# Routing lists split over more tiles, and the first rows turned inside the last attention step

**Trace summary.** The page is one execution under the profiler, slowest core; times in us unless marked ns, Lnnn a source line. Parts: engine busy times, 40 slices in busy tenths (PEclk is TensorE's granted clock), DMA queues, the critical chain, the costliest instruction groups (busy, mean ns, idle before and its releaser), DMA issues.

```text
span 255.9 us, 4975 instructions
## 1 busy us (share of the span) xinstructions
PE 200.4 (78%) x1264; PEld 174.2 (68%) x1264; DVE 164.0 (64%) x567; ACT 128.8 (50%) x356; POOL 140.9 (55%) x147
## 2 busy tenths in 40 slices
PE   8668799999888886949688866899999999980000
PEld 8557699879777786937566655788888889870000
DVE  5856977887777785775976962556565656530392
ACT  2332445544643134344436542676767676752095
POOL 1077052643546558103676778766666666675590
PEclk9999999999999799977999999999999999998555
DMA  6964458538255112143123455553433231110996
GB/s 225 378 253 166 117 177 278 144 149 282 81 186 167 48 56 74 44 106 104 62 85 103 167 168 162 154 152 96 110 96 97 82 98 43 58 49 2 369 400 214
DMA packets 20298, 37.11 MB, mean 145 GB/s; under 512 B 3245, under 2 KB 11696, under 8 KB 20272
## 3 DMA queue, kind: packets, MB, share of 16 engines
q1 hardware_dynamic: 16864, 28.36, 35.2%
q0 software_dynamic: 3408, 8.45, 9.1%
HBM read 25.06 MB, written 12.65 MB: 147 GB/s over the span
## 4 chain that ended last, share of the span: by engine, by line
issue 27%; PE 24%; POOL 21%; DVE 18%; ACT 5%; DMA 2%; POOLq 0%; ACTq 0%; DVEq 0%; SPq 0%
POOL y_dram L1073 13%; PE p_c L449 4%; POOL rows_dram L1037 3%; ACT x_rows L1010 3%; PE p_y L494 3%; PE p_s L476 3%; PE p_a L517 3%; PE p_v L433 2%; PE p_v L406 2%; PE p_r L528 2%; PE p_t L508 2%; DVE back L809 2%; DMA w_hi<-y_dram 1%; DVE st L645 1%; PE p_t L458 1%
## 5 line engine op out<-in xcount | busy, mean ns | idle before, releaser
L1037 POOL DMA_INDIRECT rows_dram<-x_rows,dest_idx x32 | 32.8, 1026 | 29.4 <-DVEq L722 20.8
L855 DVE TENSOR_TENSOR parts<-p_y,parts 128x256 fp32r<-128x256 f32 x39 | 16.5, 424 | 30.4 <-ACT parts L978 27.0
L543 PE MATMUL p_c<-w_hi,parts 128*128 x104 | 35.2, 420 | 0.0
L1053 POOL TENSOR_TENSOR w_lo<-keep,w_hi 128x1536 fp32r<-128x1536 f32 x6 | 20.6, 3439 | 12.0 <-ACT x_rows L946 12.0
L569 PE MATMUL p_y<-const,keep 128*128 128x128 f32 x78 | 15.9, 286 | 14.0 <-DVE parts L855 5.3
L1047 POOL TENSOR_TENSOR space<-back 128x512 f32<-128x512 f32 x8 | 10.1, 1268 | 27.8 <-DVE back L809 27.8
L569 PEld LDWEIGHTS p_y<-const,keep 128*128 128x128 f32 x78 | 9.1, 144 | 16.1 <-issue 10.5
L543 PEld LDWEIGHTS p_c<-w_hi,parts 128*128 128x128 f32 x104 | 18.0, 192 | 2.7
L543 PE MATMUL p_v<-w_hi,parts 128*128 x52 | 18.3, 435 | 0.0
L543 PE MATMUL p_s<-w_hi,parts 128*128 x80 | 17.7, 303 | 0.2 <-issue 0.2
L984 ACT ACTIVATE cs<-p_c 128x256 f32<-128x256 f32 x26 | 10.0, 384 | 15.4 <-PE p_c L543 7.0
(11 more groups left out here) (156 smaller groups left out, 545.1 us busy)
## 6 DMA issues: line engine op xcount, KB each, us to landing
keep<-in_weights SPq DMA_DIRECT2D x8, 768.0 KB, 6.2
keep<-rows_dram SPq DMA_DIRECT2D x39, 129.5 KB
w_hi<-y_dram SPq DMA_DIRECT2D x8, 512.0 KB, 6.5
space<-in_xT SPq DMA_DIRECT2D x8, 256.0 KB, 3.5
keep<-in_x SPq DMA_DIRECT2D x8, 256.0 KB, 4.2
space<-in_ctxT SPq DMA_DIRECT2D x8, 256.0 KB, 3.8
space<-in_ctxt SPq DMA_DIRECT2D x8, 256.0 KB, 2.8
out<-x_rows SPq DMA_DIRECT2D x8, 256.0 KB, 2.6
```

The lines of the kernel that those rows point to most:

```text
L543: last = nc.tensor.matmul(dst, lhs[:, k, :], w[:].rearrange("p e n -> p (e n)")[:, bass.ds(start + col + k * width, width)], start=(n == 0 ...
L855: nc.vector.tensor_tensor(xs_lo[(k + 1) % RING], p_xt, xs_hi[(k + 1) % RING].bitcast(F32), ALU.subtract).then_inc(xlo_ok, 1)
L1037: nc.gpsimd.indirect_dma_start(rows_dram, bass.IndirectOffsetOnAxis(ap=dest_idx[:, c, b:b + 1], axis=0), x2_rows[:, b, :], None, bounds_ch ...
L1053: nc.gpsimd.tensor_tensor(w_lo[:, i, :], w_in[s], w_hi[:, i, :].bitcast(F32), ALU.subtract).then_inc(lo_ok, 1)
```

**Starting point.**

| what | value |
|---|---|
| time, median of 3 runs | 264.06 us (263.16 to 264.85) |
| the profiled execution's own time | 257.75 us |
| its span in the profile | 255.9 us |
| TensorE busy | 200.4 us, 78% |
| VectorE busy | 164.0 us, 64% |
| ScalarE busy | 128.8 us, 50% |
| GpSimd busy | 140.9 us, 55% |
| TensorE busy from 108.00 to 121.60 us, where the expert tiles begin | 10.09 of 13.60 us, granted clock 0.75 |
| the same from 121.60 to 134.00 us | 9.34 of 12.40 us, granted clock 1.00 |
| the same from 134.00 to 146.00 us | 9.83 of 12.00 us, granted clock 1.00 |
| the same from 146.00 to 165.00 us | 13.54 of 19.00 us, granted clock 1.00 |
| the same from 165.00 to 230.00 us | 64.29 of 65.00 us, granted clock 1.00 |

**Reference program.**

```python
def reference(x, ctx_1024, ...):
    x = _layernorm(x + _L0_attn_ref(x, L0_attn_Wk, L0_attn_Wv, L0_attn_Wo, L0_attn_freqs), axis=-1)
    x = _layernorm(x + _L0_xattn_ref(x, ctx_1024, ctx_1024), axis=-1)
    x = _layernorm(x + _L0_ffn_ref(x, L0_ffn_router_w, L0_ffn_up_proj, L0_ffn_down_proj), axis=-1)
    return x

# _L0_attn_ref: v = x @ Wv.T; cumsum(v * rotors) over tokens; times conj(rotors), real part; @ Wo.T
# _L0_xattn_ref: scores of x against the context, times a decay matrix, each row divided by
#                max(|row sum|, 1); the result times the context

def _L0_ffn_ref(x, router_w, up_proj, down_proj):          # E = 8, TOP_K = 2
    logits = jnp.einsum('nh,eh->ne', xt, router_w)
    probs = jax.nn.softmax(logits, axis=-1)
    scores, expert_idx = jax.lax.top_k(probs, TOP_K)
    scores = scores / jnp.sum(scores, axis=-1, keepdims=True)
    gate = jnp.zeros((N, E), dtype=xt.dtype).at[jnp.arange(N)[:, None], expert_idx].add(scores)
    h = jnp.einsum('nh,ehd->end', xt, up_proj)
    hidden = jax.nn.silu(h[..., :D]) * h[..., D:]
    out_e = jnp.einsum('end,edh->enh', hidden, down_proj)
    return jnp.einsum('ne,enh->nh', gate, out_e).reshape(B, T, H)
```

**Modification.** Four things are altered. The list of the first phase is made in step 8, right behind its count, instead of in step 9. The rows of the first expert tile are turned by TensorE and copied by ScalarE inside step 9. The choice of experts for the third group (both rounds, and the mark) moves from step 9 and from ahead of the tiles into tile 0, between the low part of tile 1's rows and the silu product of tile 0. The counts and lists of the second and third phase, which stood in tiles 1, 2 and 7, 8, are halved and stand in tiles 1, 2, 5, 6 and 7 to 10.

```diff
--- before.py
+++ after.py
@@ -434,6 +434,13 @@
                                             start=(k == 0), stop=(k == KC - 1))
                 return last
 
+            def turn_rows(k):
+
+                pe.wait_ge(xs_ok[k % XS], 16 * (k // XS) + 16)
+                for c in range(KC):
+                    last = nc.tensor.transpose(p_xt[:, c, :], xs[k % XS][:, c * P:(c + 1) * P], ident)
+                last.then_inc(xt_ok, 1)
+
             def step(i, s, has):
                 if isinstance(i, int) and i == 0:
                     pe.wait_ge(const_in, 16)
@@ -516,6 +523,9 @@
                     for q in range(2):
                         last = nc.tensor.matmul(p_a[:, q, :], att_div[:, q, :], c_in[1 - s][:, q, :], start=True, stop=True)
                     last.then_inc(av_ok, 1)
+                if i == PAIRS + 1:
+                    pe.wait_ge(r1_ok, PAIRS)
+                    turn_rows(0)
                 if has(-2):
                     keep_busy(idle[4], ident, 0)
                     pe.wait_ge(x2T_ok, i - 1)
@@ -561,13 +571,9 @@
                     down_at = weights_at(k - 2, "down_at")
                 if has(0):
                     up_at = weights_at(k, "up_at")
-                if has(1):
-                    pe.wait_ge(xs_ok[(k + 1) % XS], 16 * ((k + 1) // XS) + 16)
-                    if has(0):
-                        pe.wait_ge(xlo_ok, k + 1)
-                    for c in range(KC):
-                        last = nc.tensor.transpose(p_xt[:, c, :], xs[(k + 1) % XS][:, c * P:(c + 1) * P], ident)
-                    last.then_inc(xt_ok, 1)
+                if has(0) and has(1):
+                    pe.wait_ge(xlo_ok, k + 1)
+                    turn_rows(k + 1)
                 if has(0):
                     s = k % RING
                     pe.wait_ge(xlo_ok, k + 1)
@@ -725,10 +731,18 @@
 
             def count_tiles(g):
 
-                starts = first_tile[g]
+                count_done(g)
+                count_upto(g)
+
+            def count_done(g):
+
                 bias = HALF if g == 2 else -HALF
                 link(nc.vector.tensor_scalar(part[:], ends[g][:], bias, 1.0 / P, ALU.add, ALU.mult))
                 link(nc.vector.tensor_scalar(done[:], part[:], ROUND, -ROUND, ALU.add, ALU.add))
+
+            def count_upto(g):
+
+                starts = first_tile[g]
                 link(nc.vector.tensor_tensor(upto[0][:, E:], done[:], starts[:, 0:E], ALU.subtract))
                 link(nc.vector.tensor_tensor(jump[:], starts[:, 1:E + 1], done[:], ALU.subtract))
                 for m in range(3):
@@ -737,8 +751,12 @@
 
             def list_tiles(g):
 
+                list_experts(g)
+                list_rows(g)
+
+            def list_experts(g):
+
                 n = PHASES[g]
-                starts = first_tile[g]
                 row = const[:, C_ROW:C_ROW + n]
                 link(nc.vector.tensor_tensor(past[:, 0:n, :], row.unsqueeze(2).to_broadcast([P, n, E]),
                                              upto[3][:, E:].unsqueeze(1).to_broadcast([P, n, E]), ALU.is_ge))
@@ -746,6 +764,12 @@
                                              ALU.mult))
                 link(nc.vector.tensor_reduce(leaps[:, 0:n], jumped[:, 0:n, :], AX_X, ALU.add))
                 link(nc.vector.tensor_reduce(expert[:, 0:n], past[:, 0:n, :], AX_X, ALU.add))
+
+            def list_rows(g):
+
+                n = PHASES[g]
+                starts = first_tile[g]
+                row = const[:, C_ROW:C_ROW + n]
                 link(nc.vector.scalar_tensor_tensor(tile_at[:, 0:n], leaps[:, 0:n], starts[:, 0:1], row, ALU.add, ALU.add))
                 link(nc.vector.tensor_scalar(row_idx[g][:], tile_at[:, 0:n], float(E * REGION), float(P), ALU.min, ALU.mult))
                 link(nc.vector.tensor_scalar(expert_idx[g][:], expert[:, 0:n], float(E - 1), float(W_END), ALU.min, ALU.mult))
@@ -786,10 +810,9 @@
                 if where == (8, 2):
                     dve.wait_ge(zeros_ok, 7)
                     count_tiles(0)
+                    list_tiles(0)
                 if where == (9, 2):
-                    list_tiles(0)
                     low_part(7)
-                    choose(2, 0)
 
             def step(i, s, has):
                 if has(-2):
@@ -844,9 +867,6 @@
                 step(i, i % 2, lambda k: 0 <= i + k < PAIRS)
 
 
-            choose(2, 1)
-            mark(2)
-
             def tile(k, has):
                 if has(1):
                     g, kk = phase_of[k + 1], in_phase[k + 1]
@@ -860,6 +880,10 @@
                                                    row[:, D:D + 1], ALU.not_equal, ALU.add).then_inc(put_idx_ok, 1)
                     nc.vector.tensor_scalar(first_one[(k + 1) % RING][:], row[:, D + 1:D + 2], code[g][:, kk:kk + 1],
                                             -0.5, ALU.is_equal, ALU.add).then_inc(first_ok, 1)
+                if k == 0:
+                    choose(2, 0)
+                    choose(2, 1)
+                    mark(2)
                 if has(0):
                     dve.wait_ge(silu_ok, k + 1)
                     dve.wait_ge(gate_ok, k + 1)
@@ -876,21 +900,28 @@
                     destinations(2)
                 if k == 1:
                     pass_over(0)
-                    count_tiles(1)
+                    count_done(1)
                 if k == 2:
-                    list_tiles(1)
+                    count_upto(1)
                 if k == 3:
                     choose(3, 0)
                 if k == 4:
                     choose(3, 1)
                     mark(3)
+                if k == 5:
+                    list_experts(1)
                 if k == 6:
+                    list_rows(1)
                     destinations(3)
                 if k == 7:
                     pass_over(1)
-                    count_tiles(2)
+                    count_done(2)
                 if k == 8:
-                    list_tiles(2)
+                    count_upto(2)
+                if k == 9:
+                    list_experts(2)
+                if k == 10:
+                    list_rows(2)
 
             tiles(tile)
 
@@ -956,6 +987,9 @@
                 if has(-2):
                     act.wait_ge(t2_ok, i - 1)
                     nc.scalar.activation(x2T[:], p_t[:], ACT.Copy).then_inc(x2T_ok, 1)
+                    if isinstance(i, int) and i == PAIRS + 1:
+                        act.wait_ge(xt_ok, 1)
+                        nc.scalar.activation(xs_hi[0], p_xt, ACT.Copy).then_inc(xhi_ok, 1)
                     act.wait_ge(lg_ok, i - 1)
                     nc.scalar.activation(logits[:, bass.ds(2 * (i - 2), 2), :], plog, ACT.Copy).then_inc(logits_ok, 1)
 
```

**Predicted.** Tiles 0 to 10 were taken as bound by VectorE's routing, VectorE again in tiles 1 and 2, then SyncE's row loads. -0.3 - 1.2 + 0.9 = -0.6, rounded to -0.5 us: 263.5 us, 8 times in 10 between 261.0 and 266.4.

**Outcome.** The kernel now needs 2.2% more time.

| | before | changed |
|---|---|---|
| median of 42 runs each | 264.39 us | 266.31 us |
| lowest and highest | 257.5 and 268.14 us | 262.59 and 270.73 us |
| the profiled execution's own time | 257.75 us | 265.05 us |
| its span | 255.9 us | 263.3 us |
| TensorE busy | 200.4 us | 201.6 us |

The ratio is 1.0218, with a 95% interval of 1.0175 to 1.0261: slower, by about 2%. It sets the shortest executions of both kernels against each other, and those of the kernel before reach far down (257.5 us) while most lie near 264 us, so the medians of all runs differ by less, by 1.9 us (0.7%). The busy times hardly differ, so the time is in waits.

What follows compares the result with a forecast made beforehand.

Steps and rivals of the forecast that it cites:

- The placement stays where it was, so -0.3 us at the start: Third group's placement ahead of tile 1: choice waits for tile 1's low part, mark about 116.1 us against 116.27 before; -0.3 us.
- TensorE idle in front of the placement instead of behind, a longer stay at the low clock: Ahead of the third group's placement: idle time moves in front; the sum of -0.6 us was rounded to -0.5 for this.
- -1.2 us in tiles 1 and 2: Tiles 1 and 2: five and three operations leave VectorE, 1.8 us, of which TensorE's waits give back about 1.2 us.
- +0.9 us for the second list in tile 6: Tile 6: last four list operations precede the fourth group's destinations, so row loads 9 and 10 start about 0.9 us later.
- Behind the loads nothing changes: Behind TensorE's wait for row loads, up to 160.71 us before: TensorE is busy throughout, so no change in time.
- The strongest way to the other side: Tile 6's list delays loads, tiles 1 and 2 gain nothing, late clock adds its microsecond: 266.5 us; slower by over 1%: 0.21.

**Why the prediction was wrong.**

Forecast: 263.5 us, no real change. Measured: 266.31 us by the medians, 1.0218 by the ratio, slower.

**The main cause is that the third group's expert choice was moved into tile 0.** TensorE's placement of that group, ahead of tile 1 in its program, needs the mark that ends the choice. VectorE starts the choice only behind the low part of tile 1's rows, which waits for ScalarE's table load and copy (116.56 us), so it runs from 117.55 to 120.85 us, and TensorE stands idle for 4.99 us. With only the choice put back in front of the tiles the kernel took 262.5 us beside 265.3 us for the kernel before (ratio 0.9879, 0.9811 to 0.9947), and the placement came 10.0 us behind the last residual addition, against 13.0 us in the changed kernel and 13.3 us before. The first list in step 8 and the turning in step 9 win some 3 us there, 13.3 down to 10.0; the moved choice took them back.

**Second cause: row load 9.** The second list ends in tile 6, and load 9, which had waited for scatters, now waits for the list and goes out 3.6 us later than the scatters would have let it. From the placement to the turning of tile 9 the changed kernel takes 27.0 us, with the second list whole again 24.7 us, before 24.2 and 24.5 us. With the second list whole and the choice put back, the kernel took 257.8 us beside 262.4 us (ratio 0.9908).

Set against the median of the kernel before run beside each, the four kernels are at +1.9 us (as changed), +1.3 (only the second list whole), -2.8 (only the choice back) and -4.6 (both). The choice in tile 0 is thus worth 4.8 or 5.9 us and the spread second list 0.6 or 1.8. In the traces, from the last residual addition to the turning of tile 15, the choice is worth 3.1 or 5.7 us and the list 2.7 or 5.3; the larger numbers hold the low clock, which the kernel with both back was spared. The choice comes out larger each time; how large the list's part is in the time is less certain. Against the kernel before, the choice shows as a gain of 3 us that did not come, and the list as time lost behind the placement.

The prediction's steps:

- *The placement stays where it was, so -0.3 us at the start.* Right: 13.02 us from the residual addition instead of 13.28. That the choice sets the placement, and why, was read rightly. The forecast did not see that this is a cost of 3 us: it was never set beside the same change without the moved choice.
- *TensorE idle in front of the placement instead of behind, a longer stay at the low clock: 0.1 us.* The idle time grew from 2.23 us ahead of tile 1's turning to 4.99 us, and the low clock moved behind it, onto tile 1. The kernel before had its low stretch too (0.50 from 112 to 117 us). With the second list whole in both, the choice in tile 0 made the stretch from placement to tile 9 24.69 us and not 22.82: 1.9 us more. With the second list spread in both it was 27.04 and not 26.41: 0.6 us more. That the two figures differ fits the low clock, which the kernel with only the choice back had too (0.54 for 3.7 us) and the one with both back had not (1.00). In the changed kernel tile 1's up product took 2.70 us at the low clock, where tile 2's took 1.47 at 1.00. So the low clock costs over a microsecond, not 0.1, but it is no cost of the moved choice alone: the kernel before paid it as well.
- *-1.2 us in tiles 1 and 2.* The mechanism is real: with the halves alone tile 8 was turned 1.5 us earlier behind the placement. It is lost again, since load 9 comes late, and in the changed kernel tile 8 came 22.3 us behind the placement, later than the 21.6 us before: beside the low clock, ScalarE started late twice there (2.61 and 2.06 us with no recorded releaser).
- *+0.9 us for the second list in tile 6.* **This is the step that failed, by its size.** It counted four operations of 0.23 us, as if the list ended 0.9 us after the point where the loads began before. But the list's second half stands behind the low part of tile 7's rows and the silu product of tile 6, and VectorE waited 3.86 us there for ScalarE, so the list ended at 145.07 us, 2.8 us after the 142.3 us at which the scatters would have let load 9 go. This is no accident of one trace: in two other kernels with the list in tile 6, the halves alone and the choice put back alone, VectorE waited 2.6 and 3.2 us at this place and the list ended 2.5 us too late. From the placement to tile 9, the stretch in which the prediction had -1.2 and +0.9, it measured +2.6 to +2.8 us.
- *Behind the loads nothing changes.* Right: from tile 15 to tile 38 both take 58.5 or 58.6 us.
- *The strongest way to the other side, 266.5 us: the list in tile 6 holds the loads with no gain left, and the late clock adds its microsecond.* Close in its parts to what happened, at 266.3 us. That the number came so near is in part luck, as it too took the list for 0.9 us late; slower by over 1% was given a chance of 0.21.

Of the 7.4 us between the two traces 5.0 lie ahead of the last residual addition and can come without the change: a second trace of the unchanged kernel has the same late starts in step 8 (15.96 us from one residual addition to the next against 16.02, and 10.12 in the first trace), and so has the fastest variant, with the second list whole and the choice back, at 257.8 us. Whether the first rows' turning in step 9 makes these late starts more frequent is open: all six traces with it took 15.0 us or more from one addition to the next, and one of the four without. The 1.9 us between the medians agree with the 2.2 to 2.4 us found behind that addition. From that addition to tile 15 the kernel with only the second list whole is as short as the kernel before, and its median is still 1.3 us longer. Why the kernels with the choice in tile 0 had not one run under 262 us in 65, when the kernel before goes down to 257.3 us, is not shown.

**What to carry to other kernels.**

Moving a dependent chain behind a first product frees the product, but ask at once which in-order engine waits for the end of that chain next: here TensorE's own placement stood a few instructions further on, and the free product bought only a longer wait. A piece that may be spread over tiles has a deadline, the moment at which its consumer's other conditions are met; splitting it cost nothing here up to that moment (the third list, in tiles 7 to 10) and 2.4 us of a 3.6 us lateness beyond it. The lateness is to be counted from the engine's actual schedule, with its waits, and not by the length of the pieces. When one part of a change looks neutral because it takes back what another part wins, price each part alone before adding them.

**What the runs showed of the hardware.**

Engines sometimes start late with no recorded releaser, in different places from one execution to the next: 4.46 us on ScalarE and 4.48 us on VectorE in step 8 of the changed kernel, 5.76 and 3.00 us in one trace of the unchanged kernel, none there in the other. Near the turning of tiles 7 and 8 ScalarE had one or two such late starts, of 1.1 to 3.0 us, in every one of the ten traces. Single executions of one unchanged kernel, over several chips, went from 257.28 to 268.14 us. The granted clock was about half for some microseconds around the first expert tiles in nine of the ten traces, also where the placement had waited for nothing (0.54 from 120.2 to 123.9 us with the choice back alone). The queues marked as instruction in the page of the profile moved 12 packets with 0.20 MB and 14 with 0.11 MB. The Trainium skill, "Runtime: NRT & Kernel Launch", "Instruction fetch mechanics", has each sequencer fetch its code in 16 KiB blocks through a DMA queue of its own, mostly hidden; the 12 packets agree in size (0.20 MB / 12 = 16.7 KB), the 14 do not (0.11 MB / 14 = 7.9 KB). That such fetches are the late starts is a guess which no run here shows.
